# Step-input rows of a selective scan read from DRAM to all partitions, in a two-layer decoder on one core

## The edit

The B and C rows of `x_proj` are both written to DRAM once per chunk and read back to all partitions two at a time, B into a new tile `bs`, C into `cs` as before. The product `m_xp` has 48 columns in place of 128. `wdt` lies in the two PSUM banks that the spread rows had. The split into bfloat16 parts and the spreading products are gone. VectorE reads a B row from `bs` and waits for its DMA. In the turns of the second layer the first centring of the attention scores comes after state 5 (it was after state 4), the first sums after state 6, and the second centring after state 8 as before; GpSimd's scaling moves by one state with it. The two halves of the first Gelu are parted, with the last scaling of its products between them. In the first layer the addition and norm behind cross attention work in PSUM, with the small addition of eps on GpSimd; the choice of expert and its row numbers are worked out in PSUM; the late expert pair comes before a step of linear attention on VectorE, and after the products of the gate on TensorE. The expert weights of a pair are read ahead of its rows, and the wait for the rows' arrival comes after them.

```diff
+
+            def residual_ln_psum(self, dve, c, name, resid, k, dst):
+
+                ps = two(self.ring.filled(dve, c, name))
+                dve.tensor_tensor(ps, ps, resid[:], ALU.add)
+                dve.drain()
+                self.moments_dve(dve, ps, eps=False)
+                self.ring.free(self.apply_dve(dve, c, k, ps, dst), name)
...
-            wdt = alloc(lb, "wdt", [P, KI, CH])
+            bs = alloc(lb, "bs", [P, 2, 2, CH])
...
-            dtr, c_rows = xd_f[0:DTR, :], xd_f[32 + NST:32 + 2 * NST, :]
+            dtr, bc_rows = xd_f[0:DTR, :], xd_f[DTR:XP, :]
+            wdt = psum[:, 0:2, :].rearrange("p b (k n) -> p (b k) n", k=2)
             b_n = psum[:, 2:4, :].rearrange("p b (k n) -> p (b k) n", k=2)
             softplus = xbuf[:, :, TAPS - 1:]
-            s_c, s_c_out, s_cs = sem("c_rows_landed"), sem("c_rows_out"), [sem(f"c_spread_{i}") for i in range(2)]
+            s_bc, s_bc_out = sem("b_c_rows_landed"), sem("b_c_rows_out")
+            s_bs, s_cs = ([sem(f"{r}_spread_{i}") for i in range(2)] for r in "bc")
 
...
-            b_ring = make_ring("b", [(f"B{k}", "dve", 1) for k in range(NST // 2)], 0, 2)
...
                     for i in range(TT):
                         slot = q % PAIRS * TT + i
-                        row = sp.value_load(table[0:1, 0, slot:slot + 1], min_val=0, max_val=BATCH * REGION - P)
-                        sp.dma_start(xg[:, place(q), i, :], rows_dram[bass.ds(row, P), :]).then_inc(s_e_in[place(q)], 16)
                         e = sp.value_load(table[0:1, 1, slot:slot + 1], min_val=0, max_val=NE - 1)
                         sp.dma_start(we[:, place(q), i, :], t["e_W"][bass.ds(e, 1), :, :].rearrange("e p n -> (e p) n")
                                      ).then_inc(s_e_in[place(q)], 16)
+                    if q % PAIRS == 0:
+                        sp.wait_ge(s_sent, (q // PAIRS + 1) * CPB * TT * 16)
+                    for i in range(TT):
+                        slot = q % PAIRS * TT + i
+                        row = sp.value_load(table[0:1, 0, slot:slot + 1], min_val=0, max_val=BATCH * REGION - P)
+                        sp.dma_start(xg[:, place(q), i, :], rows_dram[bass.ds(row, P), :]).then_inc(s_e_in[place(q)], 16)
...
                 def table_made(b):
 
                     sp.wait_ge(s_tab, b + 1)
-                    sp.wait_ge(s_sent, (b + 1) * CPB * TT * 16)
...
-                def c_first(c):
+                def bc_first(c):
 
                     if not isinstance(c, int) or c:
-                        for s in s_cs:
+                        for s in s_bs + s_cs:
                             sp.wait_ge(s, c * (NST // 4) * 16)
-                            sp.sem_inc(s_c_out, 1)
+                            sp.sem_inc(s_bc_out, 1)
                     SM["xd"].wait(sp, c, 1)
-                    sp.dma_start(c_dram[:, :], c_rows).then_inc(s_c, 16)
-                    sp.wait_ge(s_c, c * 16 + 16)
-                    sp.sem_inc(s_c_out, 1)
-                    c_spread(c, 0)
-
-                def pair_in(k):
-                    sp.dma_start(cs[:, k % 2].rearrange("p n t -> p (n t)"),
-                                 c_dram[2 * k:2 * k + 2, :].rearrange("n t -> (n t)").unsqueeze(0).to_broadcast([P, 2 * CH])
-                                 ).then_inc(s_cs[k % 2], 16)
-
-                def c_spread(c, k):
-
-                    if k >= 2:
-                        SM["hc"].wait(sp, c, 2 * k - 2)
-                    elif not isinstance(c, int) or c:
-                        SM["hc"].wait(sp, c - 1, NST - 2 + 2 * k)
-                    pair_in(k)
+                    sp.dma_start(bc_dram[:, :], bc_rows).then_inc(s_bc, 16)
+                    sp.wait_ge(s_bc, c * 16 + 16)
+                    sp.sem_inc(s_bc_out, 1)
+                    bc_spread(c, 0)
+
+                def pair_in(dst, first, k, s):
+                    sp.dma_start(dst[:, k % 2].rearrange("p n t -> p (n t)"),
+                                 bc_dram[first + 2 * k:first + 2 * k + 2, :].rearrange("n t -> (n t)").unsqueeze(0).to_broadcast([P, 2 * CH])
+                                 ).then_inc(s[k % 2], 16)
+
+                def bc_spread(c, k):
+
+                    for used, dst, first, s in (("scanned", bs, 0, s_bs), ("hc", cs, NST, s_cs)):
+                        if k >= 2:
+                            SM[used].wait(sp, c, 2 * k - 2)
+                        elif not isinstance(c, int) or c:
+                            SM[used].wait(sp, c - 1, NST - 2 + 2 * k)
+                        pair_in(dst, first, k, s)
...
                     attn_residual(c)
                     if scan:
-                        states(it, range(3, 5))
-                        project(it, 5)
+                        states(it, range(3, 6))
+                        project(it, 6)
                     Y.scale_pool(pool, c, 0)
                     if scan:
-                        add_state(it, 5)
-                        states(it, range(6, 9))
+                        add_state(it, 6)
+                        states(it, range(7, 9))
                         project(it, 9)
                     Y.scale_pool(pool, c, 1)
                     if scan:
...
                 def route(c):
 
                     ps = X.ring.filled(dve, c, "lg")
-                    X.ring.free(dve.tensor_copy(lg[:], ps[:, 0:TT * NE].rearrange("p (t e) -> p t e", t=TT)), "lg")
-                    dve.drain()
-                    T["top"].by(dve.tensor_reduce(top1[:], lg[:], axis=AX, op=ALU.max))
-                    dve.drain()
-                    dve.tensor_tensor(eq[:], lg[:], top1[:].unsqueeze(2).to_broadcast([P, TT, NE]), ALU.is_equal)
-                    dve.drain()
-                    dve.tensor_tensor(eq[:], eq[:], first_key[:].unsqueeze(1).to_broadcast([P, TT, NE]), ALU.mult)
-                    dve.drain()
-                    dve.tensor_reduce(fk[:], eq[:], axis=AX, op=ALU.max)
-                    dve.drain()
-                    T["onehot"].by(dve.tensor_tensor(eq[:], eq[:], fk[:].unsqueeze(2).to_broadcast([P, TT, NE]), ALU.is_equal))
+                    at = ps[:, 0:TT * NE].rearrange("p (t e) -> p t e", t=TT)
+                    T["top"].by(dve.tensor_reduce(top1[:], at, axis=AX, op=ALU.max))
+                    dve.drain()
+                    dve.tensor_tensor(at, at, top1[:].unsqueeze(2).to_broadcast([P, TT, NE]), ALU.is_equal)
+                    dve.drain()
+                    dve.tensor_tensor(at, at, first_key[:].unsqueeze(1).to_broadcast([P, TT, NE]), ALU.mult)
+                    dve.drain()
+                    dve.tensor_reduce(fk[:], at, axis=AX, op=ALU.max)
+                    dve.drain()
+                    X.ring.free(dve.tensor_tensor(eq[:], at, fk[:].unsqueeze(2).to_broadcast([P, TT, NE]), ALU.is_equal), "lg")
+                    T["onehot"].by(dve.drain())
 
                 def rows_of(c):
 
                     dve.drain()
                     ps = X.ring.filled(dve, c, "rk")
-                    dve.tensor_tensor(pr[:], ps[:, 0:TT * NE].rearrange("p (t e) -> p t e", t=TT),
-                                      base[:].unsqueeze(1).to_broadcast([P, TT, NE]), ALU.add)
-                    dve.drain()
-                    dve.tensor_tensor(pr[:], pr[:], eq[:], ALU.mult)
-                    X.ring.free(dve.tensor_tensor(base[:], base[:], ps[:, TT * NE:(TT + 1) * NE], ALU.add), "rk")
+                    at = ps[:, 0:TT * NE].rearrange("p (t e) -> p t e", t=TT)
+                    dve.tensor_tensor(at, at, base[:].unsqueeze(1).to_broadcast([P, TT, NE]), ALU.add)
+                    dve.drain()
+                    dve.tensor_tensor(at, at, eq[:], ALU.mult)
+                    dve.tensor_tensor(base[:], base[:], ps[:, TT * NE:(TT + 1) * NE], ALU.add)
                     dve.drain()
                     dve.wait_ge(s_kept_pos, c * 16 + 16)
-                    T["pos"].by(dve.tensor_reduce(pos_f[:], pr[:], axis=AX, op=ALU.add))
+                    X.ring.free(dve.tensor_reduce(pos_f[:], at, axis=AX, op=ALU.add), "rk")
+                    T["pos"].by(dve.drain())
...
-                    linear_attention(it, 1)
                     if late is not None:
                         now, X.ring = X.ring, ring_e
                         pair_moments(late, "3", c - 1, True)
                         pair_norm(late, "3")
                         X.ring = now
+                    linear_attention(it, 1)
...
-                    X.residual_ln(dve, c, "ao", x_1, 1, x_2[:, :, 0:D])
+                    X.residual_ln_psum(dve, c, "ao", x_1, 1, x_2[:, :, 0:D])
...
-                def split_bc(c, ring, rc):
-
-                    ps = ring.filled(dve, rc, "xd")[:, 0:CH]
-                    dve.tensor_copy(xd_f[0:64, :], ps[0:64, :])
-                    dve.tensor_copy(xd_r[32:64, :], ps[32:64, :])
-                    dve.tensor_copy(xd_r[64:P, :], ps[64:P, :])
-                    dve.drain()
```

(141 more changed lines are left out.)

## What the kernel has to compute

```python
def step(h, inp):                      # selective scan of the second layer, 16 states per channel
    u_t, d_t, b_t, c_t = inp
    dA = jnp.exp(d_t[..., None] * A)
    h = dA * h + (d_t * u_t)[..., None] * b_t[:, None, :]
    y = jnp.einsum('bdn,bn->bd', h, c_t)
    return (h, y)
...
xz = x @ in_proj_w.T
x_branch, z_branch = jnp.split(xz, 2, axis=-1)
...
x_dbl = x_conv @ x_proj_w.T
dt_lr, B_ssm, C_ssm = jnp.split(x_dbl, [DT_RANK, DT_RANK + D_STATE], axis=-1)
dt = jax.nn.softplus(dt_lr @ dt_proj_w.T + dt_proj_b)
A = -jnp.exp(A_log)
y = _selective_scan(x_conv, dt, A, B_ssm, C_ssm, D_param)
y = y * jax.nn.silu(z_branch)
return y @ out_proj_w.T
```

## Baseline

| what | value |
|---|---|
| time, median of 3 runs | 1874.12 us (1871.67 to 1875.79) |
| the profiled execution, its time | 1870.3 us |
| its span in the profile | 1868.5 us, granted TensorE clock 0.938 |
| busy over the span | TensorE 84%, VectorE 63%, GpSimd 46%, ScalarE 45% |
| busy in 100 us from 800 us on (experts and scan of chunk 0) | TensorE 44.29, VectorE 89.56, GpSimd 85.27 us, clock 0.69 |
| busy in 100 us from 1100 us on (the second layer's loop) | TensorE 88.13, VectorE 76.84, GpSimd 66.09 us, clock 0.95 |
| products that spread B, L2367, 128 of them | 273 ns each, beside a 98 ns weight load |
| the five VectorE operations of the split, L1429 to L1436, 8 times each | 417, 427, 443, 427 and 430 ns |
| DMA | 95.08 MB, 51 GB/s on average |

### Profiler output for the unedited kernel

One profiled execution on the slowest core, in us unless ns is written; L12 is line 12 of the kernel. 1 busy time (PEld: TensorE's weight loads), 2 busy tenths in 40 slices (PEclk: granted clock), 3 DMA queues, 4 the chain that ended last, 5 costly groups with the idle time before them and its releaser, 6 DMA issues. The chain is left out here.

```text
span 1868.5 us, 24993 instructions
## 1 busy us (share of the span) xinstructions
PE 1572.0 (84%) x7536; PEld 1329.0 (71%) x7536; DVE 1173.9 (63%) x2167; ACT 841.1 (45%) x1694; POOL 855.0 (46%) x630
## 2 busy tenths in 40 slices
PE   6999999989898755545789989989989899789887
PEld 5888888877776644434677767877777678677776
DVE  3466466464645587789788787796887876752100
ACT  2343343333343443455655656566556555543221
POOL 1112112112122167478686686675875866841000
PEclk9999999999999977777899999999999999899999
DMA  6502202232200305313410101001001000000000
GB/s 249 218 6 62 65 3 62 65 94 70 58 19 19 92 23 147 106 41 108 137 29 21 28 22 26 22 18 30 22 20 31 25 21 24 18 15 1 1 6 6
DMA packets 72250, 95.08 MB, mean 51 GB/s; under 512 B 38572, under 2 KB 51936, under 8 KB 68976
## 3 DMA queue, kind: packets, MB, share of 16 engines
q1 hardware_dynamic: 69008, 78.39, 14.3%
q10 hardware_dynamic: 864, 9.47, 1.2%
q0 software_dynamic: 2304, 6.32, 1.2%
HBM read 66.03 MB, written 28.11 MB: 50 GB/s over the span
## 5 line engine op out<-in xcount | busy, mean ns | idle before, releaser
L295 PE MATMUL psum<-h,sb_f_h 128*128 128x256 f32 x2048 | 466.2, 388 | 37.0 <-DVE xmlp_p L399 23.9
L295 PEld LDWEIGHTS psum<-h,sb_f_h 128*128 128x128 f32 x2048 | 396.9, 195 | 98.0 <-DVE xmlp_p L399 23.9
L1092 POOL TENSOR_TENSOR hc<-hs,cs 128x1024 f32<-128x1024 f32 x128 | 301.3, 2354 | 162.6 <-DVE hs L1458 145.0
L1458 DVE TENSOR_TENSOR_SCAN hs<-hs,h_carry,psum 128x256 f32<-128x256 f32 x512 | 340.6, 728 | 30.5 <-ACT hs L1862 15.0
L1097 POOL TENSOR_TENSOR y<-y,hc 128x1024 f32<-128x1024 f32 x128 | 301.4, 2354 | 25.8 <-issue 25.8
L1862 ACT ACTIVATE hs<-dt,sb_v_alog 128x256 f32<-128x256 f32 x512 | 216.3, 497 | 19.1 <-POOL hc L1092 9.4
L1893 ACT ACTIVATE h<-psum,sb_v_s 128x256 f32<-128x256 f32 x128 | 53.5, 469 | 272.2 <-PE psum L295 272.1
L1451 DVE TENSOR_TENSOR psum<-wdt,psum 128x1024 f32<-128x1024 f32 x128 | 156.6, 1223 | 13.2 <-issue 2.7
L295 PE MATMUL psum<-xmlp_xT,sb_f_w 128*128 128x256 f32 x512 | 120.7, 399 | 9.3 <-ACTq L284 8.1
L295 PEld LDWEIGHTS psum<-xmlp_xT,sb_f_w 128*128 128x128 f32 x512 | 101.8, 201 | 27.0 <-ACT xmlp_xT L278 7.1
L427 POOL TENSOR_TENSOR xmoe_p<-xmoe_p,xmoe_rs 128x616 f32<-128x616 f32 x32 | 39.2, 1246 | 95.8 <-DVE xmoe_rs L409 95.8
(11 more groups left out here) (273 smaller groups left out, 2935.5 us busy)
## 6 DMA issues: line engine op xcount, KB each, us to landing
cs<-c_dram SPq DMA_DIRECT2D x64, 256.0 KB, 3.3
we<-in_e_W SPq DMA_DIRECT2D x32, 384.0 KB, 3.4
rows_dram<-we ACTq DMA_DIRECT2D x6, 1542.0 KB, 11.1
rows_dram<-we SPq DMA_DIRECT2D x8, 1156.5 KB, 7.8
sb_f_h<-in_f_h SPq DMA_DIRECT2D x16, 512.0 KB, 6.2
xg<-rows_dram SPq DMA_DIRECT2D x32, 128.5 KB, 2.8
rows_dram<-xo SPq DMA_DIRECT2D x32, 128.0 KB, 2.5
sb_f_w<-in_f_w SPq DMA_DIRECT2D x3, 1024.0 KB, 10.2
```

Of the source, the lines that this page charges most:

```text
L295: last = pe.matmul(ps[:, j * CH:(j + 1) * CH], w[:, k, m * P:(m + 1) * P], rhs[:, k, :], start=k == 0, stop=k == kt - 1)
L1092: SM["hc"].by(pool.tensor_tensor(out=hc[:], in0=hs[:, n % HS], in1=cs[:, k % 2, n % 2].unsqueeze(1).to_broadcast([P, KI, CH]), op=ALU.mult))
L1458: ins = dve.tensor_tensor_scan(h[:, j, :], h[:, j, :], b_n[:, j, :], h_carry[:, j, n:n + 1], ALU.mult, ALU.add)
```

## Forecast, written ahead of the run

TensorE was taken to bound the second layer's loop, VectorE the stretch from 800 us on. Gains of 12, 18, 4 and 3 us plus a little Gelu, near 38 us, less 5 us for DMA, gave 1841 us, range 1822 to 1862.

## Measured

Run time went down by 0.51%.

| | before | after |
|---|---|---|
| time, median of 7 runs each | 1873.55 us (1869.05 to 1877.46) | 1863.05 us (1861.72 to 1867.12) |
| ratio of the times | | 0.9949, 95% interval 0.9934 to 0.9965 |
| span in the profile, granted clock | 1868.5 us, 0.938 | 1861.3 us, 0.93 |
| TensorE instructions of matmul | 7536 | 7408 |

The kernel became 0.5% faster, 10.5 us by the medians and 7.2 us by the two profiled spans.

The account below looks back on a forecast made before the run.

Parts of the forecast that it names:

- 3 us of TensorE's wait gone in each turn, 18 us in all: Second layer's loop: a state in VectorE's first gap brings the second centring some 4 us earlier; 18 us over six turns.
- 12 us for the spreading products: Second layer's loop: eight pairs of spreads a turn leave TensorE, about 1.8 us, some 12 us over seven turns.
- the parted Gelu: Turns of the second layer: parting the Gelu should give less than 1 us a turn.
- The DMA of the B rows: Ordered queue also waits for GpSimd's use of C; VectorE waits where GpSimd runs late: 5 us off, mostly middle stretch.
- 4 us less most of a 5 us penalty: VectorE's stretch from 800 us: the split's five operations fall away, 2.1 us a chunk, 4 us in all; DMA penalty against.
- The first layer: First layer: may give 3 us by its shorter norm and earlier expert weights.
- all the rest: Outside the loop: 4 us from the split in VectorE's stretch, 3 us from the first layer, against 5 us for DMA.

## Looking back

### Why the prediction was wrong

**The main cause.** The new order of the turn took next to no idle time off TensorE: 66.7 us in turns 2 to 6, against 68.8 us in the changed kernel with the old order. It moved one state of the scan ahead of VectorE's first centring, and the same edit moved that state ahead of GpSimd's first scaling of the attention probabilities, for which TensorE's transposes wait. A state costs VectorE about 4.2 us and GpSimd about 5.1 us (a product and a sum of 2.35 us each and the gaps). In turns 2 to 6, TensorE's wait for the centring, 20.6 us before, is gone from its larger waits, and its wait for the two scalings rose from 14.6 to 33.1 us. With the two scalings alone put one state earlier in GpSimd's list, the kernel took 1823.44 us, against 1863.05 us with the change and 1871.11 us before. The new order put alone into the kernel before took 1884.47 us, 0.74% more. The old order put into the changed kernel took 1845.02 us, 18.0 us less than with the new one.

Not all of the 33.1 us is the added state. The first scaling of a turn came 14.6 us after its scores began, where it had been 11.5 us, and the wait for it rose by 10.6 us over the five turns. The wait for the second rose by 8.0 us, though that scaling followed its scores in 12.3 us where it had been 15.7 us: read from the rows, this is the rest of the wait for the second centring, which TensorE now meets one step further on. The kernel with the early scalings cut the first wait from 16.6 to 2.6 us and the second only from 16.5 to 12.7 us. It has the second scaling earlier than any other kernel here, and no run moved only one of the two.

**The step that failed: 3 us of TensorE's wait gone in each turn, 18 us in all.** The step was that one state put into VectorE's gap brings the second centring forward by 4 us and TensorE with it. Measured in the changed kernel, the new order costs 18.0 us in place of giving 18 us. The count looked at VectorE and TensorE and left out that GpSimd's list had been shifted by the same edit. In one turn of before, GpSimd stood idle for 2.29 us before state 5 and then scaled; a further state of 5.1 us does not fit into 2.29 us, so the scaling had to come some 3 us later, as it did. The size of the step was right on its condition: in the changed kernel with VectorE's new order and the scalings early, turns 2 to 6 took 613.26 us, and with the old order of both 628.38 us, which is 3.0 us a turn. The earlier second scaling has its share in that.

**The second term that was too large: 12 us for the spreading products.** Eight pairs at 0.22 us a turn are what TensorE no longer does, and the busy time shows it: with the old order and without the spreads, turns 2 to 6 had 7.4 us less of it, 1.5 us a turn. But the idle time grew by 4.5 us, so that these turns were 2.9 us shorter, and turns 1 to 7 together 6.7 us, with the parted Gelu and the waits for B rows in it. These are single executions, and 2.9 us is within what equal pieces differ by. A likely reason is that some spreads had filled time in which TensorE would have waited: the wait for the scalings is 17.5 us in the five turns where it was 14.6 us, the one for VectorE's `xb` 1.9 us a turn where it was 1.5 us. No run took the spreads away by themselves, so this is not shown.

**A cost that the prediction had no term for: the granted clock.** In turns 2 to 6 it was 0.97 before and 0.95 after, and 0.97 again with the old order or with the scalings early. The changed kernel needed 573.5 us for the same 2600 matmuls that took 559.6 and 562.5 us in those two. Against the old order this is the whole loss of these turns: 13.8 us more busy time, and 2.1 us less idle time. In the rows, products at the lower of the two levels, 1.2 GHz in place of 2.4, follow the longer waits. Ten transposes after 3.62 and 3.09 us of waiting took 2.71 us each time, at a granted clock of 0.50, where ten took 1.52 us in the last chunk. Before the change, 32 hidden products after a wait of 4.1 us took 8.86 us in four turns and 10.01 us in one, where 7.07 us is usual. This agrees with the Trainium skill, TensorE: Matmul & The Clock Gate, Part 1, which says that the clock of the idle array is throttled to half and that activity releases it. Not all of it is explained so. The 64 products that follow a wait of 1.2 us near the end of a turn took 17.1 or 15.6 us in the changed kernel, and 14.2 us in every one of the five turns with the new order put alone into the kernel before. That kernel had the same waits for the scaling, 33.3 us, and a clock of 0.97. So the new order alone did not bring the clock down; it fell only where this order, late scaling included, came together with the rest of the change, and why is left open.

**The DMA of the B rows was held rightly to be cheap in the loop, but for another reason.** The prediction expected VectorE to wait where GpSimd is late with the C rows, mostly beside the experts. VectorE waited 46.2 us for B rows over the kernel. Of that, 21.3 us, or 4 to 4.5 us a turn, fell in turns 2 to 6 and came from 20 loads of keys and values that stood 18 us in front of the last pair in SyncE's queue. With that pair moved ahead of them the wait vanished and the time stayed, 1864.54 us against 1863.05 us. VectorE has idle time behind that place, so the wait only changed its name. In the scan of chunk 0, beside the experts, the waits came to 15.7 us, and what they cost was not tried. That piece was 2.5 us shorter than before, where 4 us less most of a 5 us penalty was forecast; but with the new order put alone into the kernel before, which leaves this piece as it was, it was 3.7 us shorter too, so the 2.5 us are within the scatter. The B pair of the loop was issued 0.13 us after the last of the 20 loads. This agrees with the Trainium skill, DMA: Bandwidth & Descriptors, Anatomy of one DMA, by which the wait for a semaphore lies with the issuing sequencer, ahead of the dispatch. The section describes GpSimd's path, and this is SyncE's queue.

**Two gains were larger than forecast.** From the last chunk's out-projection to the end the changed kernel takes 174.54 us and the one before 183.26 us; the parted Gelu was forecast at less than 1 us a turn. Most of it stands at the last feed-forward product of chunk 6, where half of the Gelu now ends earlier: before, TensorE waited 3.35 us for it and then did 32 products in 10.01 us; after, it does eight products, waits 0.34 us, and does the other 24 in 5.45 us. All kernels with the parted Gelu had this last piece at 173 to 176 us, both without it at 183 to 184 us; the Gelu was not tried by itself. The first layer was 6.8 us shorter in the profile. It was forecast at 3 us, and which of its small edits gave it was not tried either. The kernels with the same first layer as the changed one had it 645 to 651 us long, those with the first layer of before 653 and 656 us, so the gain is there and its size is known to some 5 us only.

**In sum** turns 1 to 7 were forecast to give 12 us by the spreads, 18 us by the order and little by the Gelu, and cost 10.9 us; all the rest was forecast to give 7 us less a penalty of 5 us for the DMA, and gave 18.0 us.

The rows of the last feed-forward product, before and after, in the timeline of TensorE:

```profile
1761.42 10.01 PE L307 MATMUL psum<-sb_f_w,h 128*128 128x256 f32 x32 [3.35 <-ACT h L1900]
```

```profile
1759.43 1.89 PE L313 MATMUL psum<-sb_f_w,h 128*128 128x256 f32 x8
1761.67 5.45 PE L313 MATMUL psum<-sb_f_w,h 128*128 128x256 f32 x24 [0.34 <-ACT h L1896]
```

### What to carry to other kernels

When a piece of work is moved into one engine's idle time, follow it through every engine that works on it, and compare each one's own slack with its own price for the piece: here 3.9 us of room for 4.2 us on VectorE, but 2.3 us of room for 5.1 us on GpSimd. Then look where on the same way the saved wait can turn up again. An engine at 70% of the time can hold the path at one place in each turn; its place in the order is a lever of its own, and here two moves in its list were worth 40 us. What is taken from a bounding engine can come back as a wait: here 7.4 us less busy time came with 4.5 us more idle time.

### What the runs showed of the hardware that was not expected

An average clock of 0.95 in place of 0.97 over 640 us went with 11 to 14 us more of TensorE's busy time for the same matmuls, as much as the whole change gained, at nearly the same idle time as with the old order. SyncE needed 18 us to issue 20 small loads of at most 9.6 KB each, 0.75 us for one of the keys and 1.0 us for one of the values, while the 256 KB transfer of a pair of rows to all partitions needed 0.3 to 0.4 us to issue and 3.4 us (B) or 4.5 us (C) to land.
